# Posting and routing in groups of two to four tiles, with four experts' weights loaded in setup, in a graph attention and mixture-of-experts kernel

## The edit

The groups become thirteen, of 2, 4 (eleven times) and 3 tiles. The small operations are cut into single steps that the VectorE program places in five gaps of each round, between the operations of 128x256. The own values, `x1` and `xb` are loaded in chunks of eight tiles, the first of them at the end of edges. The sums are loaded at most six tiles ahead into three buffers. The rank products use bf16 operands. All weights lie in one tensor `we`, whose second half also holds setup's work tensors, the ring of gathered edge rows and post's chunks; experts 0 to 3 are loaded in setup by ScalarE's queue. In experts the weights 4 to 7 are issued by ScalarE's queue after four tables lines are in, ahead of its activations, and GpSimd gathers four tiles before it waits for them.

```diff
 # setup
+        @block.scalar
+        def _(act):
+            act.wait_ge(loaded, 16 * LOADS)
+            for e in range(E // 2):
+                load_w(act, a, g, e)
 # edges
-    kv = [sb(f"kv{i}", [P, 4, ROW]) for i in eight]
+    kv = [g.we[:, SHARED + i * 4 * ROW:SHARED + (i + 1) * 4 * ROW].rearrange("p (c r) -> p c r", c=4) for i in eight]
...
             walk(act, 0, LAST + 2, body, period=8, head=1, tail=4)
+            act.wait_ge(av_ok, QUADS)
+            load_own(act, a, g, 0, g.own_in)
+            load_x1(act, a, g, 0, g.x1_in)
+            load_xb(act, a, g, 0, g.xb_in)
 # post
-SIZES = (7, 7, 7, 7, 7, 7, 4, 3)
+SIZES = (2,) + (4,) * 11 + (3,)
+CHUNK = 8
+AHEAD = 6
-TURN_AT = turns_after(lambda i: MIX_AT[LAST[i]] + 3)
-CHOOSE_AT = tuple(TURN_AT[LAST[i]] + 3 for i in range(GROUPS))
-PLACE_AT = tuple(c + 1 for c in CHOOSE_AT)
-ROUNDS = PLACE_AT[-1] + 1
+TURN_AT = turns_after(lambda i: MIX_AT[LAST[i]] + 2)
+GAPS = 5
+PICKS, SPOTS = 16, 3
+SPOT_FROM = PICKS + 2
+def choose_from():
+    at = []
+    for i in range(GROUPS):
+        at.append(max(TURN_AT[LAST[i]] + 3, at[-1] + 4 if at else 0))
+    return tuple(at)
+CHOOSE_AT = choose_from()
+ROUNDS = CHOOSE_AT[-1] + -(-(SPOT_FROM + SPOTS) // GAPS)
...
+            def between(r, k):
+                for i in range(GROUPS):
+                    ...
+                    step = GAPS * (r - CHOOSE_AT[i]) + k
+                    if 0 <= step < PICKS:
+                        choose(i, step)
+                    if SPOT_FROM <= step < SPOT_FROM + SPOTS:
+                        spot(i, step - SPOT_FROM)
...
             for r in range(ROUNDS):
                 if r < NT:
                     msg_of(r)
+                between(r, 0)
                 for n in due(MIX_AT, r):
                     yg_of(n)
+                between(r, 1)
                 if r < NT:
                     fix_of(r)
+                between(r, 2)
                 for n in due(MIX_AT, r):
                     x2_of(n)
+                between(r, 3)
                 if 0 <= r - Y_LAG < NT:
                     y_of(r - Y_LAG)
-                for i in range(GROUPS):
-                    ...
+                between(r, 4)
...
-                if r % 9 == 4 and r // 9 < E // 2:
-                    load_w(act, a, g, r // 9)
 # experts
-            for e in range(E // 2, E):
-                load_w(sp, a, g, e)
...
-            for n in range(3):
+            for e in range(E // 2):
+                pool.wait_ge(g.w_in[e], 32)
+                pool.sem_inc(w_ready, 1)
+            for n in range(4):
                 gather(Step(0, n, YS))
-            for e in range(E):
+            for e in range(E // 2, E):
                 pool.wait_ge(g.w_in[e], 32)
                 pool.sem_inc(w_ready, 1)
...
+            act.wait_ge(to_ok, 4)
+            for e in range(E // 2, E):
+                load_w(act, a, g, e)
             walk(act, 0, MT - 1, h_of, period=YS)
```

More of the change, by code:

```diff
@@ L61 @@
 YS = 12
+WREC = KD * H + KH * D
+SHARED = E // 2 * WREC
 def wait(eng, sem, value):
@@ L193, in setup @@
     w32 = sb("w32", [P, SPC])
-    near = sb("near", [P, SPC, P])
+    near, srcf = (g.we[:, SHARED + i * SPC * P:SHARED + (i + 1) * SPC * P].rearrange("p (c e) -> p c e", c=SPC) for i in range(2))
     rec8 = sb("rec8", [P, SPC // 4, 2, 2, 2, P], I8)
-    srcf = sb("srcf", [P, SPC, P])
     pc = ps("pc", [P, 8])
@@ L816 @@
 GMAX = max(SIZES)
+CHUNK = 8
+CHUNKS = -(-NT // CHUNK)
 Y_LAG = 2
+AHEAD = 6
+SUMS, YS_KEPT = 3, 4
 def group_of(n):
@@ L840, with in_chunk, chunk_end, chunk_of @@
 MIX_AT = turns_after(lambda i: LAST[i] + Y_LAG + 2)
-TURN_AT = turns_after(lambda i: MIX_AT[LAST[i]] + 3)
-CHOOSE_AT = tuple(TURN_AT[LAST[i]] + 3 for i in range(GROUPS))
-PLACE_AT = tuple(c + 1 for c in CHOOSE_AT)
-ROUNDS = PLACE_AT[-1] + 1
+TURN_AT = turns_after(lambda i: MIX_AT[LAST[i]] + 2)
[9 more added lines that the diff above has]
+ROUNDS = CHOOSE_AT[-1] + -(-(SPOT_FROM + SPOTS) // GAPS)
 def due(at, i):
     return [n for n in range(NT) if at[n] == i]
[L852 to L857, removed]
+def in_chunk(c):
+    return min(CHUNK, NT - c * CHUNK)
+def chunk_end(c):
+    return c * CHUNK + in_chunk(c) - 1
+def chunk_of(g, c, k):
+    at = SHARED + c % 2 * (SHARED // 2) + k * CHUNK * D
+    return g.we[:, at:at + CHUNK * D].rearrange("p (t d) -> p t d", d=D)
+def load_own(eng, a, g, c, sem):
+    n = in_chunk(c)
+    for h in range(HEADS):
+        eng.dma_start(chunk_of(g, c, 0)[h * WIN:(h + 1) * WIN, 0:n, :].rearrange("n t (w d) -> n (t w) d", d=HD),
+                      rows(a["kvtab"], c * CHUNK * P, n * P)[:, D + h * HD:D + (h + 1) * HD]
+                      .rearrange("(w n) d -> n w d", n=WIN)).then_inc(sem, 16)
+def load_x1(eng, a, g, c, sem):
+    n = in_chunk(c)
+    eng.dma_start(chunk_of(g, c, 1)[:, 0:n, :],
+                  rows(a["xx"], c * CHUNK * P, n * P)[:, 0:D].rearrange("(t p) d -> p t d", p=P)).then_inc(sem, 16)
+def load_xb(eng, a, g, c, sem):
+    n = in_chunk(c)
+    eng.dma_start(chunk_of(g, c, 2)[:, 0:n, :],
+                  rows(a["xx"], c * CHUNK * P, n * P)[:, D:2 * D].rearrange("(t p) d -> p t d", p=P)).then_inc(sem, 16)
 def post(nc, a, g, s):
@@ L862, in post @@
     two, three = range(2), range(3)
-    st = [sb(f"st{i}", [P, GMAX, WPT, VW]) for i in two]
+    st = [sb(f"st{i}", [P, GMAX, WPT, VW]) for i in range(SUMS)]
     none = [sb(f"none{i}", [P, GMAX, WPT], I32) for i in two]
@@ L868, in post @@
     mT = [sb(f"mT{i}", [P, KD, P]) for i in two]
[L869 to L872, removed]
+    y = [sb(f"y{i}", [P, GMAX, D]) for i in range(YS_KEPT)]
+    own, x1, xb = ([chunk_of(g, c, k) for c in two] for k in three)
+    xn = [g.we[:, SHARED + c * (SHARED // 2) + 3 * CHUNK * D:][:, 0:GMAX * D].rearrange("p (t d) -> p t d", d=D) for c in two]
     xT = [sb(f"xT{i}", [P, KD, P]) for i in two]
@@ L877, in post @@
     lg, lg2, eq, key = (sb(x, [P, GMAX, E]) for x in ("lg", "lg2", "eq", "key"))
-    off, sel = sb("off", [P, GMAX, E]), sb("sel", [P, GMAX, E])
-    h1, h2, both = ([sb(f"{x}{i}", [P, GMAX, E]) for i in two] for x in ("h1", "h2", "both"))
+    off, sel = sb("off", [P, GMAX, E]), sb("sel", [P, 2, GMAX, E])
+    hot = [sb(f"hot{i}", [P, 2, GMAX, E]) for i in two]
+    both = [sb(f"both{i}", [P, GMAX, E], BF16) for i in two]
     top1, top2, best = (sb(x, [P, GMAX]) for x in ("top1", "top2", "best"))
-    posf = sb("posf", [P, GMAX, 2])
-    pos = sb("pos", [P, NT, 2], I32)
+    pos = sb("pos", [P, 2, NT], I32)
     line = sb("line", [P, NT, 2, 2])
-    ran = [sb(f"ran{i}", [P, E]) for i in two]
+    ran = [sb(f"ran{i}", [P, E], BF16) for i in two]
     more = sb("more", [P, E])
+    tri, ones = sb("tri", [P, P], BF16), sb("ones", [P, P], BF16)
     rev8, ecap = sb("rev8", [P, E]), sb("ecap", [P, E])
@@ L919, in load_sums @@
                 i, j = group_of(n), slot_in(n)
-                if i >= 2:
-                    wait(sp, msg_ok, FIRST[i - 2] + j + 1)
+                if i >= SUMS:
+                    sp.wait_ge(msg_ok, FIRST[i - SUMS] + min(j, SIZES[i - SUMS] - 1) + 1)
                 lasts = four_values(nc, g.lastreg[0:1, n * WPT:(n + 1) * WPT], STEPS - 1)
                 for w, last in enumerate(lasts):
[L924 to L944, removed]
+                    sp.dma_start(st[i % SUMS][:, j, w, :], a["acctab"][:, bass.ds(last * VW, VW)]).then_inc(st_in[i % SUMS], 16)
             def store_x2(i):
@@ L954, in store_xn @@
                              xn[i % 2][:, 0:SIZES[i], :]).then_inc(xn_out[i % 2], 16)
[L956 to L959, removed]
+            for n in range(AHEAD):
                 load_sums(n)
[L961 to L964, removed]
             for r in range(ROUNDS):
-                if GMAX + r < NT:
-                    load_sums(GMAX + r)
+                if AHEAD + r < NT:
+                    load_sums(AHEAD + r)
+                for c in range(2, CHUNKS):
+                    if r == chunk_end(c - 2) + 1:
+                        sp.wait_ge(fix_ok, chunk_end(c - 2) + 1)
+                        load_own(sp, a, g, c, own_in[c % 2])
+                    if r == chunk_end(c - 2) + Y_LAG + 1:
+                        sp.wait_ge(y_ok, chunk_end(c - 2) + 1)
+                        load_x1(sp, a, g, c, x1_in[c % 2])
+                    if r == MIX_AT[chunk_end(c - 2)] + 1:
+                        sp.wait_ge(x2_ok, chunk_end(c - 2) + 1)
+                        load_xb(sp, a, g, c, xb_in[c % 2])
                 for i in range(GROUPS):
[L969 to L972, removed]
                     if r == MIX_AT[LAST[i]] + 1:
                         store_x2(i)
-                        if i + 2 < GROUPS:
-                            load_xb(i + 2)
                     if r == TURN_AT[LAST[i]] + 1:
@@ L980, in _ @@
                 sp.wait_ge(xn_out[k], 16 * len(range(k, GROUPS, 2)))
-            for k in three:
-                sp.wait_ge(x2_out[k], 16 * len(range(k, GROUPS, 3)))
+            for k in range(YS_KEPT):
```

(139 more changed lines are left out.)

140 lines of the change are left out of this document (74 added, 66 removed).

## The computation

```python
x = x + _L0_gnn_ref(_layernorm(x, axis=-1), edge_index, edge_type_64, ...)
x = x + _L0_ffn_ref(_layernorm(x, axis=-1)[None], ...)[0]

def _L0_gnn_ref(...):
    ...
    agg = jax.ops.segment_sum(w[:, :, None] * V[src], dst, num_segments=N)
    msgs = jnp.where(deg[:, None, None] > 0, agg, V)
    out = msgs.reshape(N, H * D) @ Wo + bo
    x = out + node_features
    ...
    return (x - mu) / jnp.sqrt(var + 1e-05) * gamma + beta

def _L0_ffn_ref(...):
    logits = xt @ Wr + br
    top_p, top_idx = jax.lax.top_k(jax.nn.softmax(logits, axis=-1), TOP_K)
    weights = top_p / top_p.sum(axis=-1, keepdims=True)
    ...
    h = jax.nn.gelu(jnp.einsum('end,edh->enh', xe, W1) + b1[:, None, :], approximate=False)
    y = jnp.einsum('enh,ehd->end', h, W2) + b2[:, None, :]
    ...
```

## Where the time went without the edit

| what | value |
|---|---|
| time, median of 3 runs | 2660.77 us (2659.26 to 2661.11) |
| the profiled execution's own time | 2659.46 us |
| its span | 2657.7 us |
| mean granted TensorE clock over the span | 0.937 of full speed |
| PE, DVE, ACT, POOL busy, share of the span | 78%, 59%, 44%, 55% |
| HBM read, written | 406.00 MB, 100.60 MB |

### Its profile

One profiled execution on the slowest core, in us unless ns is written; L12 is line 12 of the kernel. 1 busy time (PEld: TensorE's weight loads), 2 busy tenths in 40 slices (PEclk: granted clock), 3 DMA queues, 4 the chain that ended last, 5 costly groups with the idle time before them and its releaser, 6 DMA issues. The chain is left out here.

```text
span 2657.7 us, 79730 instructions
## 1 busy us (share of the span) xinstructions
PE 2084.6 (78%) x23420; PEld 1688.5 (64%) x23421; DVE 1560.0 (59%) x4620; ACT 1173.2 (44%) x4600; POOL 1466.7 (55%) x1414
## 2 busy tenths in 40 slices
PE   2886777777777777777777456762999999999997
PEld 1553555555565555565556335552888888888886
DVE  5442788888888888888888545641333333333332
ACT  0553555555555555555555346531333333233332
POOL 2333777777777777777777202471344444444443
PEclk7998899999999999999999777756999999999999
DMA  4777999999999999999999699634222222222221
GB/s 119 248 252 235 286 302 299 300 300 299 299 301 298 300 300 299 299 300 299 300 300 299 164 227 230 139 77 153 32 36 37 37 34 35 37 36 35 34 36 29
DMA packets 489352, 507.71 MB, mean 191 GB/s; under 512 B 135575, under 2 KB 407704, under 8 KB 489142
## 3 DMA queue, kind: packets, MB, share of 16 engines
q0 software_dynamic: 102208, 286.18, 36.7%
q1 hardware_dynamic: 381814, 212.25, 28.5%
q10 hardware_dynamic: 5248, 8.39, 1.0%
HBM read 406.00 MB, written 100.60 MB: 191 GB/s over the span
## 5 line engine op out<-in xcount | busy, mean ns | idle before, releaser
L639 POOL DMA_INDIRECT edges_kv<-kvtab,g_idx x980 | 937.2, 956 | 315.7 <-issue 227.1
L1450 ACT ACTIVATE experts_hT<-experts_ph,experts_gb 128x128 f32<-128x128 f32 x840 | 239.4, 367 | 569.2 <-PE experts_ph L1472 569.2
L1367 POOL DMA_INDIRECT out<-experts_y,experts_to x105 | 246.8, 2350 | 413.8 <-DVE experts_y L1413 409.1
L1472 PE MATMUL experts_ph<-experts_xT,experts_w1t 128*128 128x128 f32 x3360 | 396.7, 277 | 0.0
L1472 PEld LDWEIGHTS experts_ph<-experts_xT,experts_w1t 128*128 128x128 f32 x3360 | 388.1, 194 | 0.1
L709 ACT ACTIVATE edges_prT<-edges_ppT 128x512 f32<-128x512 f32 x245 | 146.3, 597 | 539.1 <-PE edges_ppT L784 472.7
L1483 PE MATMUL experts_py<-g_w2e,experts_hT 128*128 x1680 | 380.1, 379 | 0.8 <-issue 0.8
L717 ACT ACTIVATE edges_pr<-edges_psc,edges_nm 128x128 f32<-128x128 f32 x980 | 346.2, 365 | 9.6 <-DVE edges_nm L662 9.6
L749 PE MATMUL edges_prel<-edges_oh,g_relp 64*128 64x256 bf16 x1470 | 125.0, 275 | 283.9 <-DVE edges_oh L653 283.9
L1483 PEld LDWEIGHTS experts_py<-g_w2e,experts_hT 128*128 128x128 f32 x1680 | 311.2, 190 | 39.1 <-issue 1.2
L689 DVE TENSOR_TENSOR edges_kT<-edges_pk,edges_rt 128x512 f32<-128x512 f32 x490 | 315.8, 686 | 25.7 <-PE edges_pk L762 7.8
(11 more groups left out here) (193 smaller groups left out, 2826.9 us busy)
## 6 DMA issues: line engine op xcount, KB each, us to landing
edges_q<-qtab SPq DMA_DIRECT2D x980, 64.0 KB
acctab<-edges_acc SPq DMA_DIRECT2D x245, 130.0 KB
edges_dt<-dts SPq DMA_DIRECT2D x245, 64.0 KB
edges_kv<-kvtab,g_idx POOLq DMA_INDIRECT x980
xx<-nodes_xo SPq DMA_DIRECT2D x49, 256.0 KB, 2.2
kvtab<-nodes_kv SPq DMA_DIRECT2D x49, 256.0 KB, 2.6
qtab<-nodes_qo SPq DMA_DIRECT2D x49, 256.0 KB, 2.8
g_w1e<-xx SPq DMA_DIRECT2D x12, 896.0 KB
```

The costliest lines, as they stand in the source:

```text
L639: pool.indirect_dma_start(out=kv[n % 8][:, i, :], out_offset=None, in_=a["kvtab"], in_offset=bass.IndirectOffsetOnAxis(ap=g.idx[:, 4 * n + ...
L1367: pool.indirect_dma_start(out=a["out"], out_offset=bass.IndirectOffsetOnAxis(ap=to[t.slot][:, 0:1], axis=0), in_=y[t.slot][:], in_offset=N ...
L1450: last = act.activation(hT[b][:, m, :], ph[b][j][:, m % 4, :], ACT.Gelu, bias=gb[t.slot % 4][:, 2 * KD + m:2 * KD + m + 1])
L1472: last = nc.tensor.matmul(ph[b][j][:, m % 4, :], w1t[b][:, c * H + m * P:c * H + (m + 1) * P], xT[b][:, c, :], start=(c == 0), stop=(c == ...
```

## Timing with the edit

The kernel now needs 3.2% less time.

The kernel after takes 2575.32 us (median of 4 runs, 2574.96 to 2578.49) against 2660.94 us before: a ratio of 0.9679, with a 95% interval of 0.9663 to 0.9696, or 85.6 us less. The profiled execution took 2575.26 us, with a span of 2573.4 us.

A forecast was written before the change was run, and what follows sets the result against it. It took DMA transfers, with VectorE waiting for sums, to limit much of post, and PE to bound experts; -37 - 12 - 8 - 14 + 8 + 5 = -58 us gave 2603 us, 2568 to 2636 in 8 of 10 cases.

The forecast's parts named there:

- Behind that PE bounds experts, unchanged.: Experts after its start: PE sets the time as before, so no gain was counted there.
- 14 us at the start of experts: Start of experts: loading the weights' second half a little earlier, with four tiles gathered ahead, gives 14 us off.
- 37 us for the weights' transfers taken out of post: Post: moving four experts' weights, 8.4 MB at 223 GB/s, away shortens VectorE's wait for sums; with early loads, 37 us off.
- 12 us for the scatters: End of post: small groups spread GpSimd's scatters, leaving only six after the last group; 12 us off.
- 8 us for the drain: End of post: the pipeline drains in six fewer rounds; 8 us off.
- 8 us on for about 150 more small operations: Post: five more groups add VectorE operations near 0.2 us, 30 us busy, mostly in idle time; 8 us on.
- 5 us on for setup: Setup: at a DMA share of 0.45 the 8.4 MB of weights mostly fit; 5 us on.
- The strongest way to the other side: Setup's gathers and tables delayed 37 us, interleaving eats post's gain: about 2672 us; slower by over 0.2% given 0.04.

## Looking back

### Why the prediction was right in direction and too small

The prediction was 2603 us, 58 us less than before; the measured time is 2575.32 us, 85.6 us less. The time lay inside its range of 2568 to 2636 us. The sum fell short by 28 us, and one term that it did not have, the pace of the tiles in experts, is 28.1 us.

**The step that failed: "Behind that PE bounds experts, unchanged."** The prediction gave the gathers ahead a price at the start of experts only and put the rest of the stage at nothing. In fact the one fourth gather is the largest single cause of the gain: put alone into the kernel before, it took the time to 2621.59 us, 38.8 us less, and with three gathers again in the new kernel the time was 2613.28 us, 38.0 us more. About 9 us of that lie at the start of the stage and 30 to 31 us in its pace.

In the loop over the tiles GpSimd issues in program order: before, the gather of tile t+3 and then the add of tile t, which waits until VectorE has finished that tile's output; after, the gather is that of tile t+4. So the next gather stands behind an add, and before the change it was asked for only about 3 to 4 us before PE needed it, where the program text suggests a lead of tiles. The timeline of the kernel before (start us, us, engine line) has on GpSimd

```profile
2211.11 2.55 POOL L1367 DMA_INDIRECT out<-experts_y,experts_to  x1 [4.90 <-DVE experts_y L1413]
2213.96 0.99 POOL L1353 DMA_INDIRECT experts_xs<-xn,experts_to  x1 [0.30 <-issue]
```

and on PE

```profile
2212.87 3.62 PE L1483 MATMUL experts_py<-g_w2e,experts_hT 128*128 x16
2216.90 0.43 PE L1461 MATMUL experts_px<-g_ident,experts_xs 128*128 128x128 f32 x2 [0.41 <-DMA experts_xs<-xn,experts_to]
```

PE starts its transposes 2.94 us after that gather was issued and was waiting for it: a ring PE, VectorE, add, gather, PE, a little longer than PE's own work. A fourth gather ahead gives the ring one more tile of slack. With it alone a tile takes 7.25 us instead of 7.56 us, which over the 100 tiles from the fifth to the last is 31 us; in the kernel after it takes 7.28 us. The page before said so in its chain of work that ended last, where the gathers made 5% of the span and GpSimd's adds 2%; the prediction went by PE's busy share, about 97% in that stretch, which hides 0.3 us in each 7.56.

**"14 us at the start of experts": right.** The start, from the first line load to the fifth tile's first product, took 61.5 us before and 46.9 us after, 14.6 us less. The fourth tile, worked on while the last weights land, gave 8.7 us of it in the kernel before with that change alone, and the second half of the weights is issued 5.9 us sooner after the first line load. What ScalarE's issuing ahead of its first activation costs was not tried.

**Post: -37 - 12 - 8 + 8 = -49 us in the sum, -53.4 us measured, and close by luck.** The terms are not what post is made of:

- "37 us for the weights' transfers taken out of post" was nearly four times too much. With the load put back into post, VectorE waited 8.7 us longer for sums, post grew by 9.9 us and the kernel by 2.8 us. The prediction took a DMA share of 0.95 in a window as the limit of the stage; without the weights that share was 0.91 from 1505 to 1700 us, against 0.90 before. What post does end with is GpSimd's scatters, 98 of them at 1.27 us, and they begin 73 us earlier within post than before.
- "12 us for the scatters" and "8 us for the drain" were near: with groups of up to seven alone put back, which undoes both, the kernel took 19.4 us more. Their workings were less so. By the listing the rounds fall from 72 to 69, by three and not six (the last choice begins at round 64 instead of 70). And GpSimd did not end with six scatters left: it still issues them almost without a break from 1700 us to the last at 1760 us, when VectorE and PE are nearly through.
- "8 us on for about 150 more small operations": the number is right, VectorE ran 150 instructions more than with the old groups, but no run gives them a price of their own. What the sum lacked is a gain for placing them between the large ones: put back into one run they cost 8.5 us, with VectorE's wait for PE's `po` at 17.7 us instead of 3.0 us.
- With the groups, the single run and the weights in post all put back, post was still 15.4 us shorter than before. That lies in the chunks and their early load, the added buffers and the bf16 rank products together; which of them carries it is open. The prediction counted the early load within its 37 us and gave the others nothing.

**"5 us on for setup": 8 us.** With the load out of setup, edges ended 7.9 us earlier. Part of it is VectorE's wait for the step table, which goes through memory at the same time as the weights: 6.1 us in the kernel after, 2.4 to 6.1 us over the four traces with the load in setup, and none without it. To this come 3.3 us between edges and post, which no term of the sum had.

The strongest way to the other side, setup delayed by the weights' full 37 us and interleaving that costs time, did not come: both parts were measured, at 8 us and at a gain of 8.5 us.

The sum as it came out is +8.1 us for setup to edges, +3.3 between edges and post, -53.4 for post, -14.6 for the start of experts, -28.1 for the pace of its tiles and +0.4 behind the last one's start, together -84.3 us in the profiled spans.

### What to carry to other kernels

Look at the chain of work that ended last before calling an engine the bound: an engine that is busy 97% can still be paced by a ring through a gather. One more gather in flight was worth 38.8 us here, the largest part of the gain from one change. Where one queue issues both loads and dependent stores in program order, a load's real lead is its nominal lead less the wait of the stores ahead of it: here a nominal lead of three tiles was one of 3 to 4 us. When a stage ends with a serial backlog on a side engine, start that backlog earlier; here 8.4 MB of traffic taken from the stage's middle gave 10 us of post and 2.8 us of the kernel. And a sum can come out near for one stage with terms that are wrong: only runs with one part put back show it.

### What the runs showed of the hardware that was not expected

The accumulating scatter of 128 rows occupies GpSimd for about 2.5 us in most tiles and for about 1.6 us in some, with the same shape: 84 and 21 of the 105 before, 88 and 17 after. The mean is 2.35 us before and 2.38 us after. What decides between the two was not tried.

In setup, transfers of 8.4 MB at 379 GB/s (DMA share 1.06 in that window) held up a small round trip through memory, issued by SyncE while ScalarE's queue carried the weights: VectorE waited 6.1 us for it in the kernel after, 2.4 to 5.0 us in three others with the same load, and not at all in the four kernels without it. So the small transfer was delayed although it had another queue.

In post the DMA share stood at 0.90 with 202 GB/s before and at 0.91 with 184 GB/s after. The same share went with different rates, and taking the weights away did not lower it.
